# Parts of the next stretches at other scan steps, and 42 identity-times-zero matmuls between the waits of TensorE, in a bidirectional state-space and expert layer

### What does this kernel compute?

```python
def step(h, ins):                       # selective scan, 512 channels x 16 states
    x_t, dt_t, B_t, C_t = ins
    h = jnp.exp(dt_t[..., None] * A) * h + (dt_t * x_t)[..., None] * B_t[:, None, :]
    return h, jnp.einsum('bdn,bn->bd', h, C_t)

def mamba_block(x, ...):
    xi, z = jnp.split(x @ in_W.T, 2, axis=-1)
    xc = silu(causal_conv_4_taps(xi) + conv_b)
    x_dbl = xc @ xproj_W.T
    dt = softplus(x_dbl[..., :RANK] @ dt_W.T + dt_b)
    y = (selective_scan(xc, dt, Bm, Cm, A, Dp)) * silu(z)
    return y @ out_W.T

y = concat([mamba_fwd(x), flip(mamba_bwd(flip(x)))]) @ proj_W.T + proj_b
x = layernorm(x + y)
shared = silu(x @ sW1 + sb1) @ sW2 + sb2
routed = sum_e combine[e] * (silu(x @ rW1[e] + rb1[e]) @ rW2[e] + rb2[e])   # top 2 of 8
out = layernorm(x + shared + routed)
```

### What was edited?

Other steps in the tables, and turns of TensorE.

All tables of the front and of the early expert units put parts at other steps, mostly by one to five; the work of each part is as before. A function `turn` is new: at the steps of `TURNS` TensorE multiplies the identity by a broadcast zero of 256 columns, once to three times. Where `y` is open (an accumulation is under way) it adds the zeros to it; otherwise it first waits until the last reader of the bank is done and then overwrites the bank. There are 7 such matmuls in each warm window, 14 in the first full one, none in the second, 2 and 4 in the last two, and 8 in the tail, into `b_ps`: 42 in all.

```diff
-PE_1 = table((-55, "x0"), (-49, "x1"), (-47, "c0"), (5, "x2"), (5, "c1"), (5, "x3"), (9, "c2"), (12, "c3"),
-             (23, "xp"), (25, "dt0"), (26, "dt1"), (28, "dt2"), (29, "dt3"), (35, "sm0"), (35, "sm1"), (43, "sm2"),
+PE_1 = table((-56, "x0"), (-50, "x1"), (-50, "c0"), (3, "x2"), (3, "c1"), (3, "x3"), (11, "c2"), (15, "c3"),
+             (19, "xp"), (26, "dt0"), (28, "dt1"), (28, "dt2"), (28, "dt3"), (37, "sm0"), (37, "sm1"), (37, "sm2"),
              (46, "sm3"))
...
-PE_FULL = table((-8, "x0"), (-3, "c0"), (1, "x1"), (4, "c1"), (5, "x2"), (8, "c2"), (11, "x3"), (14, "c3"),
-                (27, "xp"), (27, "dt0"), (27, "dt1"), (29, "dt2"), (30, "dt3"), (32, "sm0"), (32, "sm1"),
-                (36, "sm2"), (37, "sm3"), (47, "z0"), (51, "z1"), (52, "z2"), (54, "z3"))
+PE_FULL = table((-6, "x0"), (-4, "c0"), (0, "x1"), (4, "c1"), (6, "x2"), (9, "c2"), (11, "x3"), (14, "c3"),
+                (24, "xp"), (24, "dt0"), (25, "dt1"), (29, "dt2"), (30, "dt3"), (32, "sm0"), (32, "sm1"),
+                (36, "sm2"), (38, "sm3"), (43, "z0"), (51, "z1"), (51, "z2"), (54, "z3"))
...
-PROJ_PE, PROJ_ACT = {6: 0, 11: 1, 14: 2, 16: 3}, {13: 0, 17: 1, 21: 2, 25: 3}
-PROJ_PE_LAST, PROJ_ACT_LAST = {7: 0, 9: 1, 13: 2, 16: 3}, {12: 0, 15: 1, 18: 2, 20: 3}
+PROJ_PE, PROJ_ACT = {8: 0, 11: 1, 12: 2, 16: 3}, {14: 0, 17: 1, 22: 2, 25: 3}
+PROJ_PE_LAST, PROJ_ACT_LAST = {6: 0, 9: 1, 11: 2, 15: 3}, {13: 0, 16: 1, 18: 2, 20: 3}
+TURNS = ({32: ("y", 1), 33: ("y", 2), 49: ("y", 2), 60: ("y", 2)},
+         {10: ("y", 1), 12: ("y", 1), 13: ("y", 2), 21: ("y", 3)},
+         {4: ("y", 2), 6: ("y", 3), 10: ("y", 1), 13: ("y", 2), 19: ("y", 1), 26: ("y", 3), 37: ("mb", 2)},
+         {},
+         {4: ("mb", 1), 57: ("mb", 1)},
+         {0: ("y", 2), 2: ("y", 1), 42: ("y", 1)})
+TAIL_TURNS = {"2up0": 3, "2lg": 1, "2tr": 3, "3up0": 1}
+TURN = 256
...
+            def turn(w, s):
+
+                name, n = TURNS[w.at].get(s, ("y", 0))
+                if not n:
+                    return
+                if w.at == 0:
+                    pe.wait_ge(s_ident, 16)
+                out = {"y": y, "fb": fb, "mb": mb}[name]
+                opened = out is y and not w.warm and (s >= 8 or w.at > WARM)
+                assert not opened or (s // 4 - 2) % 4 < 3
+                if not opened and name in reader_of:
+                    pe.wait_ge(*reader_of[name])
+                for _ in range(n):
+                    nc.tensor.matmul(out[:, 0:TURN], ident[:, :], zero[:, 0:1].broadcast_to([P, TURN]),
+                                     start=not opened, stop=not opened)
...
                     for f, name in FRONT.pe.at_step(w, s):
                         front(f, name)
+                    turn(w, s)
...
                 for k, name in unit_and_name(names):
+                    for _ in range(TAIL_TURNS.get(f"{k}{name}", 0)):
+                        nc.tensor.matmul(b_ps[:, 0:TURN], ident[:, :], zero[:, 0:1].broadcast_to([P, TURN]),
+                                         start=True, stop=True)
                     expert(units[k], name)
```

More of the change, by code:

```diff
@@ L86, in places @@
     return {name: k + 1 for k, name in enumerate(in_order(slots))}
[L93 to L98, removed]
@@ L99 @@
-POOL_0 = table((-5, "hs0"), (-3, "hl2"), (-3, "hs1"), (-3, "hl3"), (-3, "hs2"), (-1, "hs3"), (3, "hl0"), (3, "hl1"))
-PE_1 = table((-55, "x0"), (-49, "x1"), (-47, "c0"), (5, "x2"), (5, "c1"), (5, "x3"), (9, "c2"), (12, "c3"),
-             (23, "xp"), (25, "dt0"), (26, "dt1"), (28, "dt2"), (29, "dt3"), (35, "sm0"), (35, "sm1"), (43, "sm2"),
-             (46, "sm3"))
-ACT_1 = table((-51, "X0"), (-49, "X1"), (-47, "V0"), (9, "X2"), (9, "X3"), (11, "V1"), (16, "V2"), (18, "V3"),
-              (22, "SX"), (28, "XP"), (30, "A0"), (31, "A1"), (35, "A2"), (35, "A3"), (38, "SP"))
@@ L105 @@
[L105 to L110, removed]
-             (46, "k3"))
@@ L112 @@
[L112 to L122, removed]
@@ L123 @@
-DVE_3 = table((35, "dx0"), (37, "dx1"), (42, "dx2"), (46, "dx3"))
-POOL_3 = table((-7, "hs0"), (-3, "hl2"), (-2, "hs1"), (2, "hl3"), (3, "hs2"), (3, "hs3"), (5, "hl0"), (11, "hl1"))
-PE_FULL = table((-8, "x0"), (-3, "c0"), (1, "x1"), (4, "c1"), (5, "x2"), (8, "c2"), (11, "x3"), (14, "c3"),
-                (27, "xp"), (27, "dt0"), (27, "dt1"), (29, "dt2"), (30, "dt3"), (32, "sm0"), (32, "sm1"),
-                (36, "sm2"), (37, "sm3"), (47, "z0"), (51, "z1"), (52, "z2"), (54, "z3"))
-ACT_FULL = table((0, "X0"), (3, "V0"), (5, "X1"), (6, "V1"), (11, "X2"), (15, "V2"), (17, "X3"), (22, "V3"),
-                 (24, "SX"), (28, "XP"), (28, "A0"), (32, "A1"), (32, "A2"), (34, "A3"), (36, "SP"), (52, "Z0"),
-                 (53, "Z1"), (55, "Z2"), (56, "Z3"), (58, "SZ"))
@@ L131 @@
-DVE_FULL = table((36, "dx0"), (39, "dx1"), (43, "dx2"), (45, "dx3"))
-POOL_FULL = table((3, "hs0"), (6, "hl2"), (6, "hs1"), (10, "hl3"), (17, "hs2"), (22, "hs3"), (24, "hl0"), (25, "hl1"))
+PE_0 = table((-6, "x0"), (-6, "x1"), (-6, "c0"), (-6, "x2"), (-6, "x3"), (4, "c2"), (7, "xp"), (11, "dt0"),
+             (11, "dt1"), (11, "dt2"), (11, "dt3"), (66, "sm2"), (70, "sm3"))
+ACT_0 = table((0, "X0"), (2, "X1"), (7, "S1"), (7, "V0"), (7, "S0"), (13, "X2"), (13, "X3"), (13, "V2"), (13, "S2"),
+              (13, "S3"), (13, "XP"), (14, "P0"), (15, "P1"), (15, "P2"), (17, "P3"))
@@ new lines @@
+DVE_0 = table((-6, "c1"), (-6, "c3"), (-6, "ss0"), (-3, "dx0"), (-3, "ss1"), (-3, "dx1"), (65, "ss2"), (68, "dx2"),
+              (71, "ss3"), (78, "dx3"))
+POOL_0 = table((-11, "hs0"), (-10, "hl2"), (-5, "hs1"), (-2, "hl3"), (-2, "hs2"), (-2, "hs3"), (-2, "hl0"),
+               (1, "hl1"))
+PE_1 = table((-56, "x0"), (-50, "x1"), (-50, "c0"), (3, "x2"), (3, "c1"), (3, "x3"), (11, "c2"), (15, "c3"),
+             (19, "xp"), (26, "dt0"), (28, "dt1"), (28, "dt2"), (28, "dt3"), (37, "sm0"), (37, "sm1"), (37, "sm2"),
+             (46, "sm3"))
@@ new lines @@
+ACT_1 = table((-51, "X0"), (-49, "X1"), (-47, "V0"), (3, "X2"), (9, "X3"), (10, "V1"), (15, "V2"), (20, "V3"),
+              (21, "SX"), (28, "XP"), (33, "A0"), (34, "A1"), (38, "A2"), (39, "A3"), (39, "SP"))
+DVE_1 = table((39, "ss0"), (40, "dx0"), (40, "ss1"), (40, "dx1"), (40, "ss2"), (51, "dx2"), (52, "ss3"), (52, "dx3"))
+POOL_1 = table((-56, "hs0"), (-55, "hl2"), (-49, "hs1"), (6, "hl3"), (9, "hs2"), (12, "hs3"), (15, "hl0"),
+               (20, "hl1"))
+PE_2 = table((-30, "k0"), (-16, "x0"), (-16, "x1"), (-15, "c0"), (-5, "x2"), (-1, "c1"), (3, "x3"), (5, "c2"),
+             (5, "c3"), (7, "k1"), (15, "k2"), (16, "xp"), (17, "dt0"), (21, "dt1"), (21, "dt2"), (21, "dt3"),
+             (27, "z0"), (29, "z1"), (29, "sm0"), (34, "sm1"), (34, "z2"), (34, "z3"), (34, "sm2"), (34, "sm3"),
+             (46, "k3"))
@@ new lines @@
+ACT_2 = table((-25, "K0"), (-14, "X0"), (-8, "X1"), (-8, "V0"), (0, "X2"), (4, "V1"), (4, "X3"), (8, "V2"),
+              (15, "V3"), (15, "K1"), (16, "SX"), (17, "K2"), (18, "XP"), (21, "A0"), (22, "A1"), (25, "A2"),
+              (25, "A3"), (25, "SP"), (25, "Z0"), (30, "Z1"), (33, "Z2"), (37, "Z3"), (53, "K3"), (80, "SZ"))
+DVE_2 = table((28, "dx0"), (28, "dx1"), (38, "dx2"), (42, "dx3"))
+POOL_2 = table((-12, "hs0"), (-10, "hl2"), (-9, "hs1"), (1, "hs2"), (1, "hl3"), (2, "hs3"), (3, "hl0"), (14, "hl1"))
@@ new lines @@
+PE_3 = table((-17, "x0"), (-17, "c0"), (-17, "x1"), (-14, "x2"), (-4, "c1"), (0, "x3"), (0, "c2"), (3, "c3"),
+             (16, "xp"), (21, "dt0"), (21, "dt1"), (21, "dt2"), (21, "dt3"), (30, "sm0"), (35, "sm1"), (37, "sm2"),
+             (37, "sm3"), (42, "z0"), (42, "z1"), (47, "z2"), (55, "z3"))
+ACT_3 = table((-10, "X0"), (-5, "V0"), (-3, "X1"), (0, "X2"), (2, "X3"), (2, "V1"), (6, "V2"), (8, "V3"), (16, "SX"),
+              (19, "XP"), (24, "A0"), (28, "A1"), (29, "A2"), (32, "A3"), (32, "SP"), (52, "Z0"), (52, "Z1"),
+              (57, "Z2"), (58, "Z3"), (60, "SZ"))
@@ new lines @@
+DVE_3 = table((33, "dx0"), (36, "dx1"), (38, "dx2"), (43, "dx3"))
+POOL_3 = table((-3, "hs0"), (-3, "hl2"), (-3, "hs1"), (0, "hl3"), (1, "hs2"), (1, "hs3"), (9, "hl0"), (17, "hl1"))
+PE_FULL = table((-6, "x0"), (-4, "c0"), (0, "x1"), (4, "c1"), (6, "x2"), (9, "c2"), (11, "x3"), (14, "c3"),
+                (24, "xp"), (24, "dt0"), (25, "dt1"), (29, "dt2"), (30, "dt3"), (32, "sm0"), (32, "sm1"),
+                (36, "sm2"), (38, "sm3"), (43, "z0"), (51, "z1"), (51, "z2"), (54, "z3"))
+ACT_FULL = table((-1, "X0"), (3, "V0"), (5, "X1"), (6, "V1"), (10, "X2"), (14, "V2"), (20, "X3"), (23, "V3"),
+                 (25, "SX"), (28, "XP"), (29, "A0"), (32, "A1"), (32, "A2"), (34, "A3"), (36, "SP"), (51, "Z0"),
+                 (52, "Z1"), (54, "Z2"), (56, "Z3"), (57, "SZ"))
@@ L133 @@
+DVE_FULL = table((36, "dx0"), (38, "dx1"), (41, "dx2"), (43, "dx3"))
+POOL_FULL = table((2, "hs0"), (4, "hl2"), (4, "hs1"), (13, "hl3"), (13, "hs2"), (23, "hs3"), (23, "hl0"), (29, "hl1"))
 POOL_LAST = only(POOL_FULL, lambda name: name not in ("hl0", "hl1"))
 EMPTIED_BY = {"x": "X", "c": "V", "z": "Z", "d": "A", "k": "K"}
```

(43 more changed lines are left out.)

### What did one profiled run look like?

How to read it: one execution, slowest core, us unless ns; L and a number is a source line. 1 busy time by engine, 2 the same in 40 slices (tenths; PEclk the granted TensorE clock), 3 DMA queues, 4 the chain that set the end, 5 groups by cost and what they waited for, 6 DMA issues and landing times.

```text
span 719.5 us, 6237 instructions; the slowest of 8 cores (699.8 to 719.5 us)
## 1 busy us (share of the span) xinstructions
PE 549.4 (76%) x1638; PEld 237.7 (33%) x1638; DVE 581.9 (81%) x856; ACT 451.0 (63%) x767; POOL 527.1 (73%) x260
## 2 busy tenths in 40 slices
PE   8986868875847548799966699866456786899996
PEld 3331323323311112234211234211123452466774
DVE  2386697549998999977899989899999977795546
ACT  3478967968777746655775855875755469340631
POOL 0066678748699989976998998998999989780000
PEclk9998689868987677688766789968759798589896
DMA  4365553148804524737154143154443030000000
GB/s 139 130 225 205 179 177 118 32 162 278 261 2 118 192 87 133 201 127 248 67 185 161 59 145 118 63 187 163 87 146 118 0 118 0 1 0 1 15 15 29
DMA packets 28169, 84.44 MB, mean 117 GB/s; under 512 B 3851, under 2 KB 5397, under 8 KB 22758
## 3 DMA queue, kind: packets, MB, share of 16 engines
q1 hardware_dynamic: 28134, 84.04, 36.1%
HBM read 57.41 MB, written 9.83 MB: 93 GB/s over the span
## 4 chain that ended last, share of the span: by engine, by line
PE 42%; DVE 16%; ACT 14%; POOL 12%; issue 12%; DMA 3%; SPq 1%; DVEq 0%; POOLq 0%; ACTq 0%
DVE h L1332 8%; POOL u L948 7%; PE y L1613 5%; PE fb L1471 5%; PE fb L1460 5%; ACT da L873 4%; POOL p L962 4%; DVE u L1304 3%; PE mb L1498 3%; PE mb L1460 3%; DMA fw<-in_fw 2%; PE fb L1591 2%; PE da L1550 1%; PE fb L1448 1%; PE fb L1550 1%
## 5 line engine op out<-in xcount | busy, mean ns | idle before, releaser
L1332 DVE TENSOR_TENSOR_SCAN h<-da,state,u 128x512 f32<-128x512 f32 x256 | 311.4, 1265 | 17.0 <-ACT da L873 13.1
L962 POOL TENSOR_TENSOR p<-h,c_rows 128x2048 f32<-128x2048 f32 (+1 forms) x78 | 286.8, 3682 | 40.5 <-DVE h L1332 30.8
L873 ACT ACTIVATE da<-dt_s,a_neg 128x512 f32<-128x512 f32 x384 | 254.7, 686 | 97.4 <-DVE h L1332 83.4
L948 POOL TENSOR_TENSOR u<-dtx_s,b_rows 128x512 f32<-128x512 f32 (+2 forms) x95 | 230.8, 2434 | 35.9 <-DVE h L1318 33.3
L1613 PE MATMUL y<-p,fold 128*32 128x512 f32 x504 | 87.0, 772 | 41.6 <-POOL p L962 41.5
L1318 DVE SCALAR_TENSOR_TENSOR h<-da,u 128x512 f32<-128x512 f32 x128 | 82.6, 685 | 25.7 <-ACT da L873 23.4
L1471 PE MATMUL fb<-x_t,fw 128*128 128x512 f32 x128 | 76.8, 732 | 29.9 <-DVE dt_and_rows L1113 11.7
L1304 DVE TENSOR_TENSOR u<-b_ps,dtx_s 128x1024 f32<-128x1024 f32 x64 | 89.6, 1400 | 7.0 <-ACT b_ps L782 7.0
L1460 PE MATMUL mb<-xi,fw 128*128 128x512 f32 x112 | 51.6, 603 | 9.4 <-ACT xc L751 4.3
L1471 PEld LDWEIGHTS fb<-x_t,fw 128*128 128x128 f32 x128 | 26.7, 225 | 75.3 <-issue 36.1
L1613 PEld LDWEIGHTS y<-p,fold 128*32 128x32 f32 x504 | 11.1, 120 | 101.6 <-POOL p L962 68.4
(11 more groups left out here) (288 smaller groups left out, 708.9 us busy)
## 6 DMA issues: line engine op xcount, KB each, us to landing
dt_s<-dt_d SPq DMA_DIRECT2D x16, 1024.0 KB, 7.3
dtx_s<-dtx_d SPq DMA_DIRECT2D x16, 1024.0 KB, 9.5
dt_s<-p SPq DMA_DIRECT2D x32, 256.5 KB, 3.2
dtx_s<-dt_and_rows SPq DMA_DIRECT2D x32, 256.0 KB, 3.1
b_rows<-bc SPq DMA_DIRECT2D x5, 1024.0 KB, 6.6
dtx_d<-dt_and_rows SPq DMA_DIRECT2D x16, 256.0 KB, 2.0
c_rows<-bc SPq DMA_DIRECT2D x16, 256.0 KB, 6.0
x_t<-in_x_t SPq DMA_DIRECT2D x6, 512.0 KB, 3.3
```

Of the source, the lines that this page charges most:

```text
L873: nc.scalar.activation(da[s % DA][:, :], src, ACT.Exp, scale=a_neg[:, w.dir, s:s + 1]).then_inc(s_exp, 1)
L948: nc.gpsimd.tensor_tensor(u[:, at + own:at + 4, :], dtx_s[:, i % 2, own:4, :], b_rows[:, w.buf, q:q + 1, :].broadcast_to([P, 4 - own, T]), ...
L962: op = nc.gpsimd.tensor_tensor(p[:, to:to + count, :], h[:, at:at + count, :], c_rows[:, q:q + 1, :].broadcast_to([P, count, T]), ALU.mult)
L1332: nc.vector.tensor_tensor_scan(h[:, s % RING, :], da_s, u_s, state[:, w.dir, s:s + 1], ALU.mult, ALU.add).then_inc(s_scan, 1)
```

### How fast was the old version?

| | |
|---|---|
| median of 3 runs | 723.1 us (722.2 to 724.42) |
| the profiled execution, its own time | 721.29 us |
| its span, slowest core (4) | 719.5 us |
| spans of the cores | 699.8 to 719.5 us |
| granted TensorE clock, mean of each core | 0.798 to 0.835 |
| busy, core 4 | PE 549.4, VectorE 581.9, GpSimd 527.1, ScalarE 451.0 us |
| chain that ended last | PE 42%, VectorE 16%, ScalarE 14%, GpSimd 12%, issue 12%, DMA 3% |

### Did it help?

New time over old: 0.964, so faster.

| | before | after |
|---|---|---|
| median | 722.65 us (721.7 to 724.42, 4 runs) | 696.04 us (693.45 to 703.36, 4 runs) |
| ratio, 95% interval | | 0.964 (0.9542 to 0.9739) |
| profiled execution | 721.29 us, span 719.5 us | 703.36 us, span 701.6 us |
| spans of the cores | 699.8 to 719.5 us | 683.3 to 701.6 us |
| granted clock, mean of each core | 0.798 to 0.835 | 0.817 to 0.855 |

The four times after are 703.36, 698.17, 693.92 and 693.45 us; the profiled one is the longest of them. What spreads them is told under the comparison of the cores.

A forecast was written before the change was run, and what follows sets the result against it. No engine was taken as full over the whole span; the bound changes by stretch. Warm windows 5, tail 2 and moved parts 2, minus 2 for the turns, gave 7 us less: 716 us, range 706 to 727 us.

The forecast's parts named there:

- The step that the moved parts give 2 us, since most shifts are a few steps: Across the kernel, parts moved to other steps remove some of VectorE's idle time, counted as 2 us in all.
- The step that the turns raise the clock in both warm windows, 5 us, and in the tail, 2 us, and cost 2 us: Added matmuls raise TensorE's clock: 5 us less over two warm windows, 2 us in the tail; 2 of their 18 us on the chain.
- The step that the x-projection shrinks by 1.7 us twice, and that this is on the chain: In the two warm windows, x-projections go from 5.27 to 3.56 us at full clock, 1.7 us twice within the 5 us.
- The base of the sum: Start of a full window: TensorE taken as full at a clock of 0.81, VectorE idle 6.3 of 15 us.
- The rival, that turns and shifted parts hold back matmuls and the clock is only moved about, 728 us: Turns and shifted parts delay needed matmuls; clock up at turns, down in TensorE-bound window starts; near 728 us, slower 0.21.

### Why was the prediction wrong?

The forecast was 716 us from 723.1, a gain of 7 us; 696.04 us was measured. The main cause of the outcome has two parts. The change itself is worth 14.8 us: timed again beside the kernel before, with no core of its profile at 0.8125 of the clock, it took 693.88 us against 708.67 us, ratio 0.9791 (0.9773 to 0.981). Of these, 9.1 us come from the moved parts alone (699.52 us against 708.61 us, ratio 0.9872) and most of the rest from seven turns in the second warm window (695.61 us with the moved parts and only these). The other 12 us of the first comparison come from a slower base: there the kernel before took 722.65 us, 14 us more than in the two later comparisons, while the change took 693.45 and 693.92 us in its shortest runs, the same as later. In the one execution of that base whose cores were recorded, six of eight spent some 160 us at 0.8125 of the clock in place of 1.0; for its other executions this is inferred from their times.

**The step that the moved parts give 2 us, since most shifts are a few steps.** This term failed. Without any turn they gave 9.1 us. On a base of 708.6 us the same forecast of 7 us would have ended at 702 us, 8 us too high, and 7 of these 8 are this term. The profile before had the room for it: in the two warm windows of the kernel before VectorE was idle for 14.8 and 24.1 us, with no engine full. That time is made of waits of up to 5 us between engines that each follow a fixed order, and what shifts of a few steps are worth there is what they take off such waits. The first warm window went from 74.8 to 70.4 us with the moved parts alone, its VectorE idle time from 14.8 to 10.4 us (means of eight cores); some 1 us of this is given back by a later start of the scans. In the second, VectorE's waits for ScalarE's `da` fell from 17.4 to 9.8 us, but a wait for TensorE's running sums grew from 1.0 to 5.6 us, so that the window gained only 1.3 us (77.4 to 76.1). The rest lies in small shares in the later windows and in the tail, whose long form of 67 us, on the two slowest cores of the profile before, no core with the moved parts shows. The forecast went by the size of the edit instead of the size of the waits.

**The step that the turns raise the clock in both warm windows, 5 us, and in the tail, 2 us, and cost 2 us.** The net, 5 us, came out near, and that is in part luck, as its terms were off: the whole change is 5.6 us below the moved parts alone (693.88 and 699.52 us, each beside a kernel before of 708.6 us). The first warm window is as long without the warm windows' turns as with them (68.9 and 69.3 us). In the first full window they gave nothing, as forecast: without those 14 the kernel took 694.22 us. In the tail they gave 1 us (61.3 to 60.2 us). The second warm window went from 76.1 to 72.0 us. There, with the moved parts alone, TensorE ran at 0.52 of its clock through the running sums and in-projections that ScalarE and VectorE wait for, and VectorE was idle for 5.71 us at one wait; with turns ahead of them the clock was 0.85 and that wait 1.57 us. The wait was there to be shortened because the moved parts had opened it. The turns of the tail and of the window before it go with a higher clock too: over the first 29 us of the tail it was 1.00 instead of 0.88. The forecast took 2 us for the tail from a clock of 0.86 on core 4, one of the two cores with the long tail; six of eight were at 0.95 to 0.97 and had less to regain.

**The step that the x-projection shrinks by 1.7 us twice, and that this is on the chain.** The step from a shorter matmul to a shorter window failed. With the turns on the old tables the x-projection of the second warm window took 3.60 us instead of 5.30 us, and the kernel took 709.99 us against 708.61 us, ratio 1.0013 (0.9993 to 1.0032). What TensorE gained was given back as a wait of 2.46 us for ScalarE, whose copy stands at its own step. In this kernel VectorE's wait for the running sums was 1.0 us with and without turns. Turns paid only together with the moved parts, and most where VectorE stood waiting for the matmuls behind them.

**The base of the sum.** The prediction took rows at a clock of 0.81, at the start of the second full window, for the normal price of that window, and counted TensorE as its limit. That was a spell of some 160 us that comes and goes with the same program; what starts it is not known. In the same profile of the kernel before, cores 6 and 7 did not have it; their second full window took 106.7 us, and that of cores 0 to 5 took 115.2 us. The clocks and spans of all cores stood on the page of the cores (699.8 to 719.5 us for the same program), and the prediction rests on the slowest one alone. On cores without the spell in either kernel the gain is 15.4 us (703.0 to 687.6 us), close to the 14.8 us of the later timing.

**The rival, that turns and shifted parts hold back matmuls and the clock is only moved about, 728 us.** Of this, the part on the turns held for the old tables (nothing gained at a higher clock); the shifted parts did the opposite.

What stays open: whether the change makes the spell rarer. By the mean clocks of their cores two of its four first executions look free of it (no core under 0.844), and the kernel before took 721.7 us or more in all four; but no run settles it. Which of the moved parts brings the 9.1 us was not taken apart either; only the windows and waits in which it lies are shown. And the turns of the first warm window were not tried alone: the second warm window takes 74.0 us with only its own turns and 72.0 us with all, one profile each, so they may help behind it.

### What carries over to other kernels?

Where no engine is full, price a change of program order by the waits that stand in that stretch, not by how far parts are moved. In this kernel matmuls in idle time paid ahead of matmuls that another engine was waiting for, and once the order had been changed: 7 of 42 brought some 4 us of the 5.6, and the same 42 on the old order nothing. So look first whether another engine waits long for TensorE there. Compare all cores of one profile before reading the slowest: if they run the same program and differ by 20 us, part of the base may be the chip's; look at the clock of each core in each stretch.

### What did the runs show of the hardware?

The granted clock has a third value beside the two levels of 1.2 and 2.4 GHz: 0.8125 of full speed, in spells of 158 to 162 us from first to last (with stretches at half the clock inside them, but none at the full one), on six of eight cores in one profile and four in another, and on none in six others. Pairs of cores had it together (0 to 3, and 4 with 5; 2 with 3, and 6 with 7). Cores with it took 8.5 us more where it lay on the second full window (115.2 against 106.7 us), and about 8 us where it lay on the second warm window (78.9 against 70.7 us, in the kernel with the change).

Busy time with the change from 105 to 120 us, columns as in the earlier trace rows, core 7, with the spell:

```profile
105.00:120.00 15.00, 14.44 (x30) 6.22 (x28) 12.43 (x36) 11.43 (x19) 13.71 (x11) 0.81 0.38 142
```

The same stretch of the same kernel, core 4, without it:

```profile
105.00:120.00 15.00, 13.84 (x37) 6.47 (x36) 14.32 (x42) 13.09 (x22) 13.52 (x10) 1.00 0.38 142
```

The Trainium skill, page "TensorE: Matmul & The Clock Gate", section "Part 1: The HAM clock gate (the "warmup" mystery)", names this value: a peak-current limiter takes a whole die to 13/16 of its clock when three of its cores run dense matmuls, and holds it while the load lasts. The value agrees with this case's records (0.8125). The reach and the duration that the page states do not: cores 4 and 5 had the spell while 6 and 7 of the same die were at 1.00, and it ended after some 160 us while the same work went on; the measurement decides. The page's budget of 1.95 GHz for sustained all-core dense matmul would be too low for this kernel, which has TensorE busy for 76 to 81% of the span (slowest core of each profile): six of the eight profiles show none of it.
